# Two cross-attention layers on one core: first weight slices a step later, last residual loads one per step, last low parts on VectorE

### What is the reference?

```python
q = hidden_states @ Wq;  k = encoder_hidden_states @ Wk;  v = encoder_hidden_states @ Wv
# 16 heads of 64
logits = einsum('bhqd,bhkd->bhqk', q, k) * HEAD_DIM ** -0.5 + col_bias   # bias on a few tokens
probs = softmax(logits, axis=-1)
out = einsum('bhqk,bhkd->bhqd', probs, v)
out = out @ Wo + bo + hidden_states
```

### Which lines change?

The first eight weight slices (Wo of the first layer) are loaded and split one step later. The four residual loads of the last chunk, all issued in step LAST - 8, are issued one per step in the last four steps of the main loop. The low parts of the last four pairs are computed on VectorE, behind its addition in the same step, and no longer on GpSimd. The reciprocal rows go out in four copies (`range(4)` in `rows_of`), before and after; there the diff only breaks a line.

```diff
--- before.py
+++ after.py
@@ -213,7 +213,7 @@
 
 
         L1 = NCH * PAIRS
-        SPLIT_AT = [n + 8 for n in range(8)] + [L1 - 10 + n for n in range(8)] + [L1 + 3 + n for n in range(8)]
+        SPLIT_AT = [n + 9 for n in range(8)] + [L1 - 10 + n for n in range(8)] + [L1 + 3 + n for n in range(8)]
         SLICE_OF = {at: n for n, at in enumerate(SPLIT_AT)}
 
         def slice_parts(n):
@@ -239,6 +239,9 @@
 
         def turn_bank(k):
             return q_ps if k == 0 else lg_ps[(k + 1) % 2][0]
+
+
+        TAIL = LAST - 4
 
 
         ROUND = LAST - UNIT
@@ -409,7 +412,8 @@
                 sp.wait_ge(row_in, 64 * (n + 1))
                 need(sp, on_done, k - 3)
                 sp.dma_start(bc[:, i, :], rows_d[n % 2, 2 * i:2 * i + 2, :, :].rearrange("h r q -> (h r) q")
-                             .unsqueeze(1).to_broadcast([8, 16, Q])).then_inc(bc_in[i], 16)
+                             .unsqueeze(1).to_broadcast([8, 16, Q]))\
+                  .then_inc(bc_in[i], 16)
 
 
             dup_q(0)
@@ -445,9 +449,8 @@
                     rows_of(k // 4 - 1)
                 if PAIRS <= k < LAST and s < XT:
                     load_res(c - 1, s)
-                if k == LAST - PAIRS:
-                    for t in range(XT):
-                        load_res(TOTAL - 1, t)
+                if LAST - 4 <= k < LAST:
+                    load_res(TOTAL - 1, s - 4)
             store_y(LAST - 1)
             for t in range(XT):
                 sp.wait_ge(y_out[t], 16 * TOTAL)
@@ -987,6 +990,11 @@
                     ins = nc.vector.tensor_tensor(res_tile(u), out_bank(u)[:, :], res_tile(u), ALU.add)
                 ins.then_inc(res_done, 1)
 
+            def o_low(k):
+                i = k % PAIRS
+                dve.wait_ge(oh_done, k + 1)
+                nc.vector.tensor_tensor(o_lo[:, i, :], o_f[:, k % OBUF, :], o_hi[:, i, :], ALU.subtract).then_inc(o_done, 1)
+
             def slice_low(n):
                 dve.wait_ge(sl_hi, n + 1)
                 hi, lo = slice_parts(n)
@@ -1013,6 +1021,8 @@
                     slice_low(SLICE_OF[k])
                 if k - UNIT >= 0:
                     add_out(k - UNIT)
+                if TAIL <= k - NORM < LAST:
+                    o_low(k - NORM)
 
 
         @block.gpsimd
@@ -1048,7 +1058,8 @@
             for k in STEPS:
                 if ok(k - NORM):
                     normalise(k - NORM)
-                    o_low(k - NORM)
+                    if k - NORM < TAIL:
+                        o_low(k - NORM)
 
 
 def kernel(**inputs):
```

### What did one profiled run look like?

The page is one execution under the profiler, slowest core; times in us unless marked ns, Lnnn a source line. Parts: engine busy times, 40 slices in busy tenths (PEclk is TensorE's granted clock), DMA queues, the critical chain, the costliest instruction groups (busy, mean ns, idle before and its releaser), DMA issues.

```text
span 1123.7 us, 16388 instructions
## 1 busy us (share of the span) xinstructions
PE 1097.1 (98%) x4960; PEld 789.8 (70%) x4960; DVE 722.9 (64%) x1223; ACT 508.9 (45%) x900; POOL 350.6 (31%) x269
## 2 busy tenths in 40 slices
PE   6999989999999999999999999999999999999998
PEld 6888866767667676766767667676676766767666
DVE  8766656756666666667675766657566666566552
ACT  5534444544444534445453644435444445344430
POOL 2000133333333333333333323333333333333343
PEclk9999999999999999999999999999999999999999
DMA  7966545362546345354646554352547344453522
GB/s 270 330 189 204 153 119 164 88 178 78 158 131 179 113 113 148 87 162 121 188 137 192 149 155 127 104 153 78 174 119 205 89 135 118 114 145 87 161 88 86
DMA packets 110357, 162.67 MB, mean 145 GB/s; under 512 B 34752, under 2 KB 51264, under 8 KB 109248
## 3 DMA queue, kind: packets, MB, share of 16 engines
q1 hardware_dynamic: 97248, 153.96, 47.3%
q10 hardware_dynamic: 12960, 7.63, 2.5%
q0 software_dynamic: 64, 0.03, 0.0%
HBM read 102.79 MB, written 24.71 MB: 113 GB/s over the span
## 4 chain that ended last, share of the span: by engine, by line
PE 90%; DMA 3%; SPq 2%; issue 1%; DVE 1%; POOL 1%; ACTq 0%; ACT 0%; POOLq 0%; DVEq 0%
PE bank L545 31%; PE bank L478 30%; PE bank L529 11%; PE bank L509 5%; PE bank L496 5%; PE bank L585 2%; PE bank L582 2%; PE bank L608 2%; PE bank L519 1%; DMA qa<-qa 1%; PE bank L537 1%; DMA o_f<-Wk 1%; DMA o_f<-Wv 1%; SPq L402 1%; POOL o_f L1041 0%
## 5 line engine op out<-in xcount | busy, mean ns | idle before, releaser
L665 ACT CAST qa<-bank 64x512 fp32r<-64x512 f32 x256 | 148.7, 581 | 475.1 <-PE bank L478 469.8
L1041 POOL TENSOR_TENSOR o_f<-o_f,bc 128x512 f32<-128x512 f32 x128 | 165.2, 1290 | 523.9 <-DMA bc<-rows_d 523.9
L887 DVE TRANSPOSE_TENSOR_REDUCE mred<-bank 128x16 f32<-128x512 f32 x256 | 167.7, 692 | 228.9 <-PE bank L496 228.9
L1046 POOL TENSOR_TENSOR o_lo<-o_f,o_hi 128x512 fp32r<-128x512 f32 x128 | 176.9, 1382 | 204.6 <-ACT o_hi L745 204.6
L545 PE MATMUL bank<-o_hi,wo_hi 128*128 128x512 f32 x512 | 224.6, 439 | 3.4 <-POOL o_lo L1046 2.3
L545 PE MATMUL bank<-o_lo,wo_hi 128*128 128x512 f32 x512 | 201.6, 394 | 0.0
L545 PE MATMUL bank<-o_hi,wo_lo 128*128 128x512 f32 x512 | 201.4, 393 | 0.0
L879 DVE TENSOR_TENSOR qb<-bank,qa 64x512 fp32r<-64x512 f32 x256 | 171.3, 669 | 8.8 <-ACT qa L665 4.3
L545 PEld LDWEIGHTS bank<-o_hi,wo_hi 128*128 128x128 f32 x512 | 96.7, 189 | 105.5 <-issue 70.6
L966 DVE TRANSPOSE_TENSOR_REDUCE dsum<-probs 128x16 f32<-128x512 f32 x256 | 164.2, 674 | 1.3 <-ACT probs L732 1.3
L732 ACT ACTIVATE probs<-bank 128x512 f32<-128x512 f32 x256 | 139.0, 595 | 13.0 <-PE bank L509 10.0
(11 more groups left out here) (118 smaller groups left out, 1084.4 us busy)
## 6 DMA issues: line engine op xcount, KB each, us to landing
bc<-rows_d SPq DMA_DIRECT2D x128, 256.0 KB
qa<-qa SPq DMA_DIRECT2D x128, 128.0 KB, 2.3
qb<-qa SPq DMA_DIRECT2D x128, 128.0 KB, 2.4
x_f<-x_d SPq DMA_DIRECT2D x36, 256.0 KB, 4.3
x_f<-xT SPq DMA_DIRECT2D x32, 256.0 KB, 4.2
res<-xT SPq DMA_DIRECT2D x32, 256.0 KB, 4.6
x_d<-res SPq DMA_DIRECT2D x32, 256.0 KB, 4.4
res<-x_d SPq DMA_DIRECT2D x28, 256.0 KB, 4.3
```

The source lines that it names most:

```text
L665: nc.scalar.copy(qa[0:D, buf, h, :], q_bank(k)[h * D:(h + 1) * D, :]).then_inc(qhi_done, 1)
L887: nc.vector.tensor_reduce(mred[:, buf, 16 * h:16 * h + 16], lg_ps[buf][h][:, :].rearrange("p (b q) -> p b q", q=32), AX_X, ALU.max, apply_ ...
L1041: nc.gpsimd.tensor_tensor(o_f[:, k % OBUF, :], o_f[:, k % OBUF, :], bc[:, k % 4, :], ALU.mult).then_inc(on_done, 1)
L1046: nc.gpsimd.tensor_tensor(o_lo[:, i, :], o_f[:, k % OBUF, :], o_hi[:, i, :], ALU.subtract).then_inc(o_done, 1)
```

### What were the times without the change?

| | |
|---|---|
| median of 3 runs | 1127.17 us (1124.92 to 1130.13) |
| profiled execution: time, span | 1125.55 us, 1123.7 us |
| PE busy | 1097.1 us (98%) |
| VectorE (DVE) busy | 722.9 us (64%) |
| ScalarE (ACT) busy | 508.9 us (45%) |
| GpSimd (POOL) busy | 350.6 us (31%) |
| mean granted clock of TensorE | 0.995 |

### What was expected?

PE, busy 98% of the span, was taken as the bound, with gains only where it waits and in the slower clock behind; 3.3 + 1.8 + 3.6 = 8.7 us takes 1127.2 to 1118.5 us, between 1114.5 and 1122.5.

### Faster or slower?

New time over old: 0.9896, so faster.

The changed kernel took 1115.36 us (median of 4 runs, 1113.63 to 1117.18) against 1126.76 us of the kernel before, run beside it: a ratio of 0.9896, 95% interval 0.9864 to 0.9927. Timed again later, on the chip of the last experiments, it took 1114.55 us (6 runs, 1113.19 to 1114.97), ratio 0.9866 (0.9838 to 0.9893). It is faster by 1.0 to 1.3%; the forecast of 1118.5 us, 0.8%, has the sign right and the size too small, and both times lie inside its range (1114.5 to 1122.5 us), the second just above the lower end.

The account below looks back on a forecast made before the run.

Parts of the forecast that it names:

- The blocked queue: Step 8, SyncE: third slice's load waits for the last store of v, delaying the copy of q; 3.3 us saved.
- The rival: Loads-last experiment, step 8: splitting on ScalarE and VectorE and the slice's traffic hold PE; no gain, within 1 us; no chance given.
- The residual loads: Step LAST - 8: four issues of 1.86 us precede a copy of q, PE waits 1.76 us; spreading saves 1.8 us.
- The low parts: Drain: GpSimd's low parts delay its products; moving them to VectorE saves 2.3 + 1.3 = 3.6 us.
- The way to a slower kernel: Last steps and first output projections: residual loads delay copies, late slices stall 1 to 2 us a step; 1130 us, slower 0.03.
- The copies of the reciprocal rows: Reciprocal rows' output: copies the same in both programs, the diff only breaks a line; no term in the sum.

Follow-up runs that it names:

- the last experiments: Beside the kernel before (1129.15 us): changed kernel unedited 1114.55 us; with its first eight slices back 1120.11 us; with its four residual loads together again in LAST - 8 1117.9 us.

### Why the prediction came out right in sign and small in size

The main cause of the gain is that SyncE's queue is no longer blocked in step 8. The load of the third weight slice waited there, in program order, for a store to land, and everything behind it waited too, a copy of q among it that PE needs. Putting only the slices back into the changed kernel made it 5.6 us slower (1120.11 us against 1114.55), of 14.6 us that the whole change gained in that timing; slices a step later alone gained 4.6 us (0.9955, 0.9937 to 0.9972). Lengths of stages below are measured in the profiles between PE's transposes of the maxima, one per pair of heads.

- **The blocked queue: right in mechanism.** The prediction said that SyncE stands still from 158.5 to 161.9 us and that PE then waits for a late copy. A kernel that split the slices in their old steps and only issued their loads last in the step gained too (1123.81 us against 1127.24), and PE's wait fell from 2.56 to 0.76 us. The rival, that the splitting work in that step holds PE, falls with it.
- **Its term was mis-sized: 3.3 us, against 6.0.** The prediction took the whole wait of 2.56 us off and about 1 us of slow matmuls behind it, and put the two at 3.3 us (as written they make 3.6). In truth 0.3 to 1.0 us of wait remains, and the rest is larger. In the two profiled executions that were compared first, before and after, the step with the wait took 12.2 and 8.9 us, which is the 3.3 us; the step ahead of it took 7.8 and 6.2 us, and these 1.6 us the prediction put at nothing. There the granted clock had already fallen to 0.78 before, so PE came late to the copy and seemed to wait little; in the five other profiles with the slices in their old place the clock was 1.00 up to there, the step ahead took no longer than after, and PE waited 4.0 to 4.6 us for the same copy. Measured from mark to mark, pairs 7 to 12 took 46.9 to 48.2 us in six profiles with the old slices and 41.2 to 41.8 us in five with the new order. So the step that failed is the size of this term: the loss was read from the length of the wait, and not from the length of the stage against an undisturbed one.
- **The residual loads: right place, half of the cause, half the size (1.8 us, against 3.8).** The prediction blamed the 1.86 us of issuing ahead of a copy of q. With the four loads issued in the same place but of 64 columns each in place of 512, SyncE issued as long, and PE did not wait: the copy landed 2.3 us after its issue, where it took 6.2 us behind the full loads. In an undisturbed step of the kernel before, a copy issued at 1031.5 us is used at 1038.0, and lands after 2.2 us: some 4 us to spare. Two us of later issue alone fit into that, two plus four of slower landing do not; four alone would just fit in that profile, so by this estimate it took both. By time the kernel with the small loads gained nothing (1126.69 us against 1126.75), so the part of the bytes is shown by its trace alone, where the step fell to 7.7 us. The Trainium skill, "DMA: Bandwidth & Descriptors", section "Queues, rings and completion order", says that each DMA engine takes the descriptors of a ring in order; by it a copy stands behind the megabyte issued before it. The trace agrees, with 6.2 us against 2.3. The step with the four full loads took 10.1 to 13.6 us in five profiles, against 7.7 us without them, and the one profile that the prediction was read from showed the smallest loss. Put back into the changed kernel, the four loads cost 3.4 us at the medians (1117.9 us against 1114.55); the intervals of the two overlap, but five of its six runs lay above all six of the changed kernel.
- **The low parts: right, 3.6 us against 3.9 by the traces.** The prediction took off PE's wait of 2.30 us for GpSimd's last low part, and 1.3 us of slow matmuls behind it. GpSimd's chain of products and low parts set the drain, and the slow matmuls were part of its price. In the kernel before with only the low parts of the last four pairs moved to VectorE, PE waited for none of them, and the clock stayed at 1.00 over the last 40 us. In the changed kernel the last product came 4.6 us sooner, counted from PE's last transpose, and not 6 as forecast; the 0.7 us to spare came out at 0.5: VectorE was done at 1102.37, PE asked at 1102.86. By time, the low parts moved alone gained 2.5 us (0.9979, 0.9965 to 0.9993).
- **The way to a slower kernel did not come.** The prediction's reason for 1130 us was that the residual loads delay copies in the short last steps, and that the late slices stall the first output projections. Loads in the last steps cost nothing when spread one per step: PE's two waits there are 1.0 us in all, before and after. With all four in one of those steps, the longer of the two grew from 0.70 to 1.24 us. And from the first output projection, at 170.5 us, to 240 us PE has no wait in the profile of the kernel after.
- **The copies of the reciprocal rows** are the same in both programs, as was said.

The three terms by the traces sum to 6.0 + 3.8 + 3.9 = 13.7 us; measured were 11.4 us (1126.76 less 1115.36) and, the second time, 14.6 us (1129.15 less 1114.55). The first timing came out 2.3 us below that sum, and by that luck nearer to the 8.7 us forecast. The changed kernel's runs also lie closer together, within 1.8 us in its second timing against 9.8 us of the kernel before beside it. What stays open is how the gain splits in unprofiled runs. Each part alone gained 1.4 to 1.8 us less than its term by the traces (4.6, 2.0 and 2.5 us), 0.75% for the three together against 1.0 and 1.3% for the whole; the residual loads spread one per step alone gave a ratio of 0.9991 (0.9972 to 1.001), which is no proof by itself.

### What carries over to other kernels?

Read what a stall costs from the length of its stage against an undisturbed stage of the same work, not from the length of the wait: a slow engine ahead of a fixed arrival time hides part of the wait, and the slow clock behind it adds to it. On a queue that issues in program order, look for the first entry that waits for something just sent, and move it behind what others need at once. When a small copy is late, look at both its issue and its time to land; moving large loads out of the step in front of it can be worth more than the issue time suggests.

### What did the runs show of the hardware that was not expected?

VectorE's low parts in the drain took 0.68 us, but 1.19 and 1.45 us where a GpSimd product ran at the same time. The timelines of the kernel after, VectorE and GpSimd:

```profile
1094.53 1.19 DVE L996 TENSOR_TENSOR o_lo<-o_f,o_hi 128x512 fp32r<-128x512 f32 x1 [0.94 <-ACT o_hi L748]
...
1096.30 1.45 DVE L996 TENSOR_TENSOR o_lo<-o_f,o_hi 128x512 fp32r<-128x512 f32 x1
...
1098.97 0.68 DVE L996 TENSOR_TENSOR o_lo<-o_f,o_hi 128x512 fp32r<-128x512 f32 x1
```

```profile
1092.50 2.67 POOL L1051 TENSOR_TENSOR o_f<-o_f,bc 128x512 f32<-128x512 f32 x2 [0.70 <-DMA bc<-rows_d]
1095.91 1.29 POOL L1051 TENSOR_TENSOR o_f<-o_f,bc 128x512 f32<-128x512 f32 x1 [0.74 <-DMA bc<-rows_d]
```

The products end at 1095.17 and 1097.20, the two long low parts 0.55 us after each (1095.72 and 1097.75), as if they began only then. In the kernel with only the low parts moved it was the same: 1.39 and 1.06 us, ending 0.55 and 0.54 us after a product, and 0.68 us for the other two. VectorE's additions, which read one input from a bank of PSUM, took 0.74 to 0.75 us there and here, beside a product or not. The Trainium skill, "SBUF — State Buffer", section "SBUF: two separate sides", says that a VectorE operation with two inputs in SBUF and a GpSimd operation hold a port in turn, each for the whole instruction. The trace agrees with that, at 1.19 and 1.45 us against 0.68. The chain had the room for it here.

The copy of q (128 KB) took 2.2 to 2.3 us to land in a calm step, 3.6 to 3.9 us in step 8, where the four copies of the reciprocal rows go out ahead of it, and 5.8 to 7.1 us behind four loads of 256 KB; behind four of 32 KB it took 2.3 us.
